# Two transformer layers on eight cores: the calls of four engines' programs in another order

**Trace summary.** The page is one execution under the profiler, slowest core; times in us unless marked ns, Lnnn a source line. Parts: engine busy times, 40 slices in busy tenths (PEclk is TensorE's granted clock), DMA queues, the critical chain, the costliest instruction groups (busy, mean ns, idle before and its releaser), DMA issues.

```text
span 87.4 us, 2019 instructions; the slowest of 8 cores (85.4 to 87.4 us)
## 1 busy us (share of the span) xinstructions
PE 75.0 (86%) x662; PEld 56.0 (64%) x662; DVE 69.7 (80%) x224; ACT 59.5 (68%) x158; POOL 49.2 (56%) x75
## 2 busy tenths in 40 slices
PE   4963999999989689678989699988999999999930
PEld 3722956656645476533555467657899998999720
DVE  3029757795989997999999889972699999998970
ACT  2422475489899668593759848889979984778500
POOL 7346999960207949646992896052497269500230
PEclk9997557999999999999999999999999999999997
DMA  0899980000000000000000000000000000011002
GB/s 10 265 198 282 319 253 6 0 0 8 0 4 4 0 0 8 0 0 4 0 0 0 0 8 0 0 0 8 0 0 0 4 4 8 0 31 29 0 0 60
DMA packets 4346, 3.30 MB, mean 38 GB/s; under 512 B 616, under 2 KB 4080, under 8 KB 4336
## 3 DMA queue, kind: packets, MB, share of 16 engines
q1 hardware_dynamic: 4048, 3.04, 12.3%
q10 hardware_dynamic: 288, 0.13, 0.6%
HBM read 2.91 MB, written 0.26 MB: 36 GB/s over the span
## 4 chain that ended last, share of the span: by engine, by line
PE 46%; DVE 26%; POOL 8%; issue 6%; DMA 5%; ACT 4%; POOLq 1%; DVEq 0%; ACTq 0%
PE score_bank L411 10%; PE score_bank L774 7%; DMA x_all<-in_x 5%; DVE xn L185 4%; DVE neg_max L415 4%; DVE shifted L423 4%; PE e_bank L317 3%; PE c_bank L730 3%; POOL attend_rstd L181 3%; DVE xf L185 2%; PE e_bank L730 2%; DVE k_act L570 2%; PE c_bank L732 2%; PE e_bank L731 2%; PE c_bank L731 2%
## 5 line engine op out<-in xcount | busy, mean ns | idle before, releaser
L411 PE MATMUL score_bank<-k_bd,q_stat 128*128 128x512 f32 x32 | 18.3, 655 | 0.3 <-DVE shifted L423 0.3
L308 POOL TENSOR_TENSOR k_bd<-k_swap,first_sb 128x512 f32<-128x512 f32 x15 | 15.4, 1048 | 2.4 <-ACT k_swap L297 2.4
L415 DVE TENSOR_REDUCE neg_max<-score_bank 128x8 f32<-128x512 f32 x16 | 10.9, 683 | 2.4 <-PE score_bank L411 2.2
L431 ACT ACTIVATE probs<-shifted 128x512 f32<-128x512 f32 x16 | 9.9, 631 | 2.1 <-DVE shifted L423 2.0
L423 DVE TENSOR_TENSOR shifted<-score_bank,neg_max 128x512 f32<-128x512 f32 x16 | 11.0, 685 | 0.3
L439 PE MATMUL turn_bank<-ident,probs 128*128 128x128 f32 x64 | 9.7, 278 | 0.5 <-ACT probs L431 0.2
L439 PEld LDWEIGHTS turn_bank<-ident,probs 128*128 128x128 f32 x64 | 7.2, 141 | 3.7 <-ACT probs L431 2.3
L447 ACT COPY probs_t<-turn_bank 128x512 f32<-128x512 f32 x16 | 9.0, 592 | 0.8 <-PE turn_bank L439 0.8
L774 PE MATMUL score_bank<-w_down,act_e 128*128 128x128 f32 x64 | 9.1, 277 | 0.4 <-DVE x_all L815 0.3
L774 PEld LDWEIGHTS score_bank<-w_down,act_e 128*128 128x128 f32 x64 | 8.0, 191 | 0.7 <-issue 0.7
L185 DVE TENSOR_SCALAR xn<-x_all,attend_moments,attend_rstd 128x128 f32<-128x128 f32 x8 | 6.0, 756 | 2.1 <-POOL attend_rstd L181 2.0
(11 more groups left out here) (161 smaller groups left out, 206.4 us busy)
## 6 DMA issues: line engine op xcount, KB each, us to landing
w_gate_up<-in_gate_up SPq DMA_DIRECT2D x1, 1024.0 KB, 8.6
w_down<-in_down SPq DMA_DIRECT2D x1, 512.0 KB, 7.4
w_sq<-in_squares SPq DMA_DIRECT2D x1, 448.0 KB, 6.4
ctx_sb<-in_ctx_t SPq DMA_DIRECT2D x1, 256.0 KB, 3.9
out<-x_all SPq DMA_DIRECT2D x2, 128.0 KB, 1.8
first_sb<-in_first SPq DMA_DIRECT2D x1, 196.0 KB, 4.0
x_all<-in_x SPq DMA_DIRECT2D x1, 192.0 KB, 4.9
x_all<-in_x ACTq DMA_DIRECT2D x1, 64.0 KB, 4.2
```

The source lines that it names most:

```text
L308: engine.tensor_tensor(k_bd[i][:, s], k_swap[l][:, t, s, :].unsqueeze(1).to_broadcast([P, HALF, SEQ]), mask.unsqueeze(2).to_broadcast([P, ...
L411: pe.matmul(score_banks[s][:], q_stat[i % 2][:, 2 * s:2 * s + 2, :], k_bd[i][:, s], start=True, stop=True).then_inc(scores_ready, 1)
L415: dve.tensor_reduce(neg_max[:, i, s * HALF:(s + 1) * HALF], score_banks[s][:].rearrange("p (h k) -> p h k", k=SEQ), AX.X, ALU.max, negate= ...
L431: act.activation(probs[i % 2][:, s], shifted[i % 2][:, s], ACT.Exp, scale=SCALE).then_inc(probs_ready, 1)
```

**Starting point.**

| what | value |
|---|---|
| time, median of 3 runs | 89.01 us (88.99 to 89.07) |
| profiled execution, its time | 89.14 us |
| its span on the slowest core (core 1) | 87.4 us |
| spans of the eight cores | 85.4 to 87.4 us |
| granted clock, core 1 / the other cores | 0.954 / 0.994 to 1.000 |
| busy: PE, DVE, ACT, POOL | 75.0, 69.7, 59.5, 49.2 us |
| chain that ended last: PE, DVE, POOL, issue, DMA, ACT | 46%, 26%, 8%, 6%, 5%, 4% |

**Task.**

```python
x = x + xattn0(layernorm(x), ctx, ctx)          # 16 heads of 8, 64 tokens per sequence, softmax
x = x + ffn0(layernorm(x))                      # xr, xk: x mixed with the token before it
                                                # sigmoid(xr @ W_r.T) * (relu(xk @ W_k.T)**2 @ W_v.T)
x = x + xattn1(layernorm(x), ctx, ctx)          # as xattn0, with biases and an output projection
x = x + moe(layernorm(x))                       # 8 experts, the best 2 by softmax weight

def moe(flat):
    scores = softmax(flat @ router_weight.T + router_bias)
    w = top-2 of scores, the others 0
    gate, up = split(flat @ gate_up_proj[e] + gate_up_bias[e])
    act = (clip(up, -7, 7) + 1) * min(gate, 7) * sigmoid(1.702 * min(gate, 7))
    return sum over e of w[e] * (act @ down_proj[e] + down_bias[e])
```

**Patch.** All operations, their engines and their semaphores stay. In the programs of PE, ACT, POOL and DVE the calls stand in another order; some move by one place, others by many. The parts of the diff with the longest moves (SyncE's program is untouched):

```diff
 @@ tensor @@
                 project_keys(pe, 1)
+                project_values(pe, 0)
                 turn_tokens(pe, 0)
                 project_queries(pe, 0)
-                project_values(pe, 0)
+                project_values(pe, 1)
+                scores(pe, 0, 0)
                 turn_tokens(pe, 1)
-                scores(pe, 0, 0)
+                scores(pe, 0, 1)
                 project_queries(pe, 1)
-                scores(pe, 0, 1)
-                project_values(pe, 1)
-                turn_tokens(pe, 2)
+                project_keys(pe, 2)
                 scores(pe, 1, 0)
                 turn_probs(pe, 0, 0)
...
                 project_queries(pe, 3)
-                project_keys(pe, 2)
                 mix_values(pe, 1)
...
                 mix_values(pe, 6)
                 turn_moe(pe, 0)
-                project_out(pe, 1)
+                turn_moe(pe, 1)
+                turn_mixed(pe, 6)
                 turn_probs(pe, 7, 0)
-                turn_mixed(pe, 6)
+                route(pe, 0)
+                turn_attention(pe, 2)
                 turn_probs(pe, 7, 1)
-                turn_attention(pe, 2)
-                turn_moe(pe, 1)
+                gate_up_unit(pe, 0)
+                project_out(pe, 2)
                 mix_values(pe, 7)
-                project_out(pe, 2)
-                route(pe, 0)
-                gate_up_unit(pe, 0)
                 gate_up_unit(pe, 1)
...
                 down_unit(pe, 8)
-                turn_weights(pe, 1)
-                gate_up_unit(pe, 14)
+                gate_up_unit(pe, 15)
                 down_unit(pe, 9)
                 down_unit(pe, 10)
-                gate_up_unit(pe, 15)
+                turn_weights(pe, 1)
                 down_unit(pe, 11)
+                sum_biases(pe, 1)
                 down_unit(pe, 12)
-                sum_biases(pe, 1)
                 down_unit(pe, 13)
 @@ scalar @@
                 copy_keys(act, 0)
+                place_values(act, 0)
                 copy_tokens(act, 0)
                 copy_keys(act, 1)
                 copy_queries(act, 0)
                 copy_tokens(act, 1)
-                place_values(act, 0)
+                place_values(act, 1)
                 copy_queries(act, 1)
...
-                copy_mixed(act, 0)
+                copy_mixed(act, 0)
+                copy_keys(act, 2)
                 exponentiate(act, 1, 1)
...
                 copy_queries(act, 3)
-                place_values(act, 1)
                 copy_mixed(act, 1)
-                copy_keys(act, 2)
+                exponentiate(act, 2, 0)
                 exponentiate(act, 2, 1)
 @@ gpsimd @@
                 zero_values(pool, 0)
+                zero_values(pool, 1)
                 attend_factor(pool, 0)
+                attend_factor(pool, 1)
                 build_keys(pool, 0, 1, k_first_built)
...
                 build_keys(pool, 3, 1, k_built)
-                zero_values(pool, 1)
+                build_keys(pool, 4, 0, k_built)
+                build_keys(pool, 4, 1, k_built)
                 mix_factor(pool, 0)
-                build_keys(pool, 4, 0, k_built)
                 mix_factor(pool, 1)
-                build_keys(pool, 4, 1, k_built)
...
                 moe_rest(pool, 1)
+                raise_logits(pool, 0)
                 moe_factor(pool, 2)
-                raise_logits(pool, 0)
 @@ vector @@
                 apply_mix(dve, 2)
-                set_biases(dve)
...
                 normalise(dve, 6)
-                apply_moe(dve, 1)
+                rank_logits(dve, 0)
+                set_biases(dve)
                 add_projected(dve, 2)
-                rank_logits(dve, 0)
                 measure_moe(dve, 2)
                 normalise(dve, 7)
+                rank_experts(dve, 0)
                 apply_moe(dve, 2)
```

More of the change, by code:

```diff
@@ L853, in _ @@
                 project_keys(pe, 1)
+                project_values(pe, 0)
                 turn_tokens(pe, 0)
                 project_queries(pe, 0)
-                project_values(pe, 0)
+                project_values(pe, 1)
+                scores(pe, 0, 0)
                 turn_tokens(pe, 1)
-                scores(pe, 0, 0)
+                scores(pe, 0, 1)
                 project_queries(pe, 1)
-                scores(pe, 0, 1)
-                project_values(pe, 1)
-                turn_tokens(pe, 2)
+                project_keys(pe, 2)
                 scores(pe, 1, 0)
                 turn_probs(pe, 0, 0)
+                turn_tokens(pe, 2)
+                turn_probs(pe, 0, 1)
+                scores(pe, 1, 1)
                 project_queries(pe, 2)
-                scores(pe, 1, 1)
-                turn_probs(pe, 0, 1)
+                mix_values(pe, 0)
+                turn_probs(pe, 1, 0)
                 scores(pe, 2, 0)
-                turn_probs(pe, 1, 0)
-                mix_values(pe, 0)
                 turn_tokens(pe, 3)
+                turn_mixed(pe, 0)
                 scores(pe, 2, 1)
-                turn_mixed(pe, 0)
                 turn_probs(pe, 1, 1)
                 project_queries(pe, 3)
-                project_keys(pe, 2)
                 mix_values(pe, 1)
@@ L879, in _ @@
                 turn_mixed(pe, 1)
+                turn_mix(pe, 0)
                 turn_probs(pe, 2, 0)
-                turn_mix(pe, 0)
-                scores(pe, 3, 1)
                 turn_probs(pe, 2, 1)
                 project_mix(pe, 0)
+                scores(pe, 3, 1)
                 mix_values(pe, 2)
+                mix_kv(pe, 0)
                 turn_mix(pe, 1)
-                mix_kv(pe, 0)
+                turn_probs(pe, 3, 0)
+                project_mix(pe, 1)
                 turn_mixed(pe, 2)
-                turn_probs(pe, 3, 0)
@@ L890, in _ @@
                 turn_probs(pe, 3, 1)
-                project_mix(pe, 1)
+                mix_kv(pe, 1)
+                turn_tokens(pe, 4)
                 mix_values(pe, 3)
-                turn_tokens(pe, 4)
-                mix_kv(pe, 1)
+                project_queries(pe, 4)
+                turn_mixed(pe, 3)
                 turn_mix(pe, 2)
-                turn_mixed(pe, 3)
-                project_queries(pe, 4)
+                scores(pe, 4, 0)
                 project_mix(pe, 2)
-                scores(pe, 4, 0)
@@ L900, in _ @@
-                mix_kv(pe, 2)
                 turn_tokens(pe, 5)
                 scores(pe, 4, 1)
+                project_queries(pe, 5)
+                mix_kv(pe, 2)
+                turn_probs(pe, 4, 0)
                 turn_mix(pe, 3)
-                project_queries(pe, 5)
+                scores(pe, 5, 0)
                 project_mix(pe, 3)
-                scores(pe, 5, 0)
+                scores(pe, 5, 1)
                 turn_tokens(pe, 6)
-                scores(pe, 5, 1)
+                turn_probs(pe, 4, 1)
@@ L909, in _ @@
+                mix_kv(pe, 3)
                 project_queries(pe, 6)
-                turn_probs(pe, 4, 0)
-                mix_kv(pe, 3)
-                turn_probs(pe, 4, 1)
+                turn_probs(pe, 5, 0)
+                mix_values(pe, 4)
                 scores(pe, 6, 0)
-                mix_values(pe, 4)
-                turn_probs(pe, 5, 0)
+                turn_mixed(pe, 4)
                 turn_probs(pe, 5, 1)
-                turn_mixed(pe, 4)
+                scores(pe, 6, 1)
@@ L918, in _ @@
                 turn_tokens(pe, 7)
-                scores(pe, 6, 1)
                 turn_attention(pe, 0)
+                mix_values(pe, 5)
                 project_queries(pe, 7)
-                mix_values(pe, 5)
                 project_out(pe, 0)
+                turn_mixed(pe, 5)
                 scores(pe, 7, 0)
-                turn_mixed(pe, 5)
+                turn_attention(pe, 1)
                 turn_probs(pe, 6, 0)
                 turn_probs(pe, 6, 1)
+                project_out(pe, 1)
@@ L948, in _ @@
                 down_unit(pe, 0)
-                turn_moe(pe, 2)
-                gate_up_unit(pe, 4)
+                down_unit(pe, 1)
                 gate_up_unit(pe, 5)
-                down_unit(pe, 1)
                 gate_up_unit(pe, 6)
                 turn_moe(pe, 3)
+                down_unit(pe, 2)
                 gate_up_unit(pe, 7)
-                down_unit(pe, 2)
                 route(pe, 1)
+                turn_weights(pe, 0)
                 down_unit(pe, 3)
                 gate_up_unit(pe, 8)
-                turn_weights(pe, 0)
+                down_unit(pe, 4)
@@ L961, in _ @@
                 gate_up_unit(pe, 9)
-                down_unit(pe, 4)
                 down_unit(pe, 5)
+                gate_up_unit(pe, 10)
+                down_unit(pe, 6)
                 sum_biases(pe, 0)
-                gate_up_unit(pe, 10)
                 gate_up_unit(pe, 11)
-                down_unit(pe, 6)
+                gate_up_unit(pe, 12)
                 down_unit(pe, 7)
-                gate_up_unit(pe, 12)
                 gate_up_unit(pe, 13)
```

(126 more changed lines are left out.)

47 lines of the change are left out of this document (23 added, 24 removed).

**Estimate beforehand.** Waits bound the time, chiefly how soon DVE gets through attention, with PE running the experts behind it. 89.0 + 0.4 (opening) - 1.2 (relieved lists) - 0.2 (tail) = 88.0 us, range 86.4 to 89.6 us.

**Outcome.** Slower: a run takes 3.9% more time than it did.

| | before | after |
|---|---|---|
| time, median | 89.00 us (4 runs, 88.88 to 89.07) | 93.75 us (4 runs, 91.81 to 94.21) |
| ratio | | 1.039 (95% interval 1.027 to 1.051) |
| profiled execution: its time, its span | 89.14, 87.4 us | 91.81, 90.0 us |
| spans of the cores | 85.4 to 87.4 us | 86.9 to 90.0 us |
| cores whose first scores ran at the half clock (1.7 us or more) | 2 of 8 | 5 of 8 |

The new order is slower by 3.9%; I had forecast 88.0 us.

What follows compares the result with a forecast made beforehand.

Steps and rivals of the forecast that it cites:

- the opening gains little, 0.4 us later: Opening: ACT places layer 0 values ahead of the first token copy; first scores at 10.7 to 12.3 us, likeliest 0.4 later.
- about 1.2 us reaches the end: Attention, 17 to 27 us: work taken off PE's and ACT's lists ahead of it saves about 1.2 us overall.
- at the tail perhaps 0.2 us: Tail: the second half's bias sum goes one down unit (0.45 us) earlier; perhaps 0.2 us comes back.
- The slower case that I named: Opening: ACT's placing delays first queries 1.2 us, POOL's key blocks meet DVE's SBUF operations; 90.0 us, chance of slower 0.26.

Runs made afterwards that it cites:

- run 5: Not a follow-up kernel: an attention run inside the kernel, whose scores took 1.93 us at the half clock and 1.02 us at the full one.

**Why the prediction was wrong.**

The forecast was 88.0 us, from 89.0 + 0.4 (opening) - 1.2 (ACT and PE relieved at 14 to 27 us) - 0.2 (tail). The kernel took 93.75 us, a ratio of 1.039.

**The main cause is PE's wait in the middle and the fall of its clock behind it.** The transpose for the feed-forward of tile 3 stands in PE's list ahead of scores that were ready, and it waits 1.17 us for DVE to finish tile 2, soon after a wait of 1.06 us for another DVE result of that tile. On four of the eight cores the granted clock then went from 2.4 to 1.2 GHz near 42 us. The way from DVE's first subtraction of the maximum for attention run 4 (shift (4, 0), in what follows) to the second for run 5 (shift (5, 1)) took about 10.2 us there instead of 8.1 us. With that transpose moved behind the scores and nothing else, no core of the profiled execution had the fall, and the ratio went from 1.039 (1.027 to 1.051) to 1.017 (1.007 to 1.027). With the opening of before put back, the same move brought it from 1.029 (1.023 to 1.035) to 1.010 (1.006 to 1.014), which is clear of noise. That is about 2% either way, about half of the loss. The wait without the fall is worth little: with a full clock the move shortened the way by 0.17 us. Matmuls that compute nothing, put into PE's waits with no call moved, also removed the falls in this stretch and brought the way to 8.1 us on every core. So in this stretch the clock is the cause, and not the wait alone. The prediction had no term for it, though the profile before had a core at 0.954 whose clock had been at 0.50 from 10 to 14 us. I treated PE's idle time as free room, when it can also be what costs PE its clock.

The page "TensorE: Matmul & The Clock Gate" of the Trainium skill says under "What's actually happening" that "the default state is throttled, and activity releases the throttle". These traces agree as far as they go: the half clock came behind waits of PE, and with extra matmuls in the same waits it came on none of the eight cores. Yet it did not come behind every such wait: four cores of the new order kept the full clock.

**Step "the opening gains little, 0.4 us later": right in mechanism, too small.** I had named the placing of the values ahead of the first token copy, with the first scores between 10.7 and 12.3 us. They started at 10.53 to 13.26 us, with a median of 11.4 us, against 9.5 us before. I had taken "about 11 us" for the old start from one core, the slowest, whose clock was at 0.50 there; six of the eight cores started at 8.8 to 10.0 us. The 1.92 us of the layer 0 values was the half clock's length too; at the full clock they took 1.05 us. By the ratios, putting the whole opening back gained 1.0% of the time (0.7% with the transpose moved); both steps have the same sign, and neither is clear of noise by itself. That an opening costs time is shown in the kernel before, where moving the value calls of PE and ACT as in the new order cost 2.2% (1.2 to 3.2), with first scores even later, at a median of 13.2 us. Which calls of the new opening cost its share is not shown: with only the value calls put back, PE waited 1.31 us for the tokens of run 1 instead, and the ratio was 1.044. The opening also weighs on the slowest core: one of the four cores near 90 us after the change had no fall near 42 us, and its first scores came at 13.26 us.

**Step "about 1.2 us reaches the end", from work taken off ACT's and PE's lists at 14 to 27 us: wrong.** On cores with a full clock the new order reached shift (4, 0) at 37.4 us instead of 40.2 us, 3.7 us sooner counted from the first scores. But that was largely work put off. DVE's constants for the experts, the end of tile 2 and the normalisation of tile 3 had stood ahead of that shift and now came behind it. On one core of each kernel with a full clock there, from shift (4, 0) to shift (5, 1) the new order lost 2.2 us, to the last shift of the attention, (7, 1), another 0.7 us, and to the first down projection of the experts 0.5 us. What was left from the first scores to the end was 0.35 us (74.10 against 74.45 us).

**Step "at the tail perhaps 0.2 us", from a bias sum that was moved earlier: nothing came.** From the first down projection to DVE's last end it was 20.45 us before and 20.44 us after. The bias sum itself came 0.7 us earlier, counted from the first down projection, but what ended last was then DVE's expert work.

**The slower case that I named** had the right first half (ACT's placing delays the first queries) with 90.0 us as its price. It left out the clock. Its second half, more collisions between POOL and DVE, did not come true over the kernel, since DVE was busy for 67.6 us instead of 69.7 us. A single one can still hurt: with the value calls put back, two scalings of DVE took 2.14 us beside POOL's key blocks, against 0.47 us in the kernel before.

**What stays open.** With the opening of before and the transpose moved, the kernel is still 1.0% slower than before. From shift (5, 1) on its milestones, on a core with full clock, are within 0.7 us of before; its first scores came at a median of 10.0 us over the eight cores, against 9.5 us. It was not tried which calls make up that rest. Nor is it known why the fall came on four cores and not on the others, as all eight had the same two waits before it.

**What to carry to other kernels.**

When calls of in-order lists are moved, price each call by what the calls behind it could have done meanwhile: a transpose that waits should stand behind scores that are ready. Read milestones to the end of the chain, since a milestone reached early may only mean that its neighbours were put off. Take old start times from several cores and not from the slowest alone. Look at waits of PE that follow closely on each other, because the slowest of eight cores sets the time, and one with a halved clock lost some 2 us here. Giving PE ready work there gained more (1.039 to 1.017) than filling the waits with idle matmuls (1.039 to 1.029). And look for a second cause on the slowest cores, since either of two can set the time.

**What the hardware did that I had not expected.**

- PE's clock was halved behind two waits of 1.06 and 1.17 us, between which it worked for about 0.9 us, in the middle of a busy kernel. The same calls, with the same two waits, left the clock up on the four other cores.
- The granted clock of a stretch can read 1.00 where PE ran at half speed. With the value calls of the new opening alone put into the kernel before, the layer 0 values took 1.91 us on core 0 at a clock of "1.00", against 1.05 us on core 0 of the new order. In the opening the length of a matmul is the better witness.
- Fourteen more matmuls shortened the slowest span and lengthened the part of the time outside it, from 1.8 us to between 2.3 and 2.9 us. No run here shows what that part is.
- Operations of DVE from SBUF to SBUF ran long beside POOL's: `xf` took 1.29 us beside a POOL operation of 1.32 us, where the same line took 0.34 us alone. The Trainium skill says in "SBUF — State Buffer", under "SBUF: two separate sides", that DVE and GpSimd share a port pair for some of their operations, and that whichever starts first holds it for its whole instruction while the other is blocked. The rows here agree: the POOL operation started 0.11 us ahead of `xf`, and `xf` ended 0.08 us behind it.
